# Low parts of the eight experts' weights: from GpSimd to VectorE, in thirds behind the routing tiles

**Profile.** How to read it: one execution, slowest core, us unless ns; L and a number is a source line. 1 busy time by engine, 2 the same in 40 slices (tenths; PEclk the granted TensorE clock), 3 DMA queues, 4 the chain that set the end, 5 groups by cost and what they waited for, 6 DMA issues and landing times. The chain is left out here.

```text
span 2182.5 us, 46637 instructions
## 1 busy us (share of the span) xinstructions
PE 1993.0 (91%) x13983; PEld 1732.2 (79%) x13983; DVE 1658.4 (76%) x4149; ACT 1436.0 (66%) x3594; POOL 894.2 (41%) x1609
## 2 busy tenths in 40 slices
PE   5999999999999974799999998999999968599997
PEld 4788888888888863588888887788888867488885
DVE  6787888878788755788888876888888857444668
ACT  3777777777777753588878874787888733245452
POOL 3434444444444320145454530444544423650506
PEclk8999999999999986899999999999999966899998
DMA  4001010000100008000000000000000021243635
GB/s 159 1 21 35 6 36 16 26 25 21 35 6 26 16 11 286 32 1 0 0 0 0 0 0 1 1 0 0 0 0 0 0 80 58 88 164 111 206 119 167
DMA packets 66378, 95.68 MB, mean 44 GB/s; under 512 B 7472, under 2 KB 56496, under 8 KB 66096
## 3 DMA queue, kind: packets, MB, share of 16 engines
q1 hardware_dynamic: 60080, 76.97, 10.9%
q0 software_dynamic: 6144, 16.79, 2.4%
HBM read 51.00 MB, written 38.54 MB: 41 GB/s over the span
## 5 line engine op out<-in xcount | busy, mean ns | idle before, releaser
L371 POOL TENSOR_SCALAR wa_prob<-wa_prob,wa_rinv 128x192 f32<-128x192 f32 x512 | 236.9, 478 | 419.4 <-DVE wa_rinv L555 419.2
L1104 ACT CAST la_pThi<-la_b_t 128x512 fp32r<-128x512 f32 x512 | 292.3, 588 | 141.1 <-PE la_b_t L1420 133.7
L1175 DVE TENSOR_TENSOR la_pTlo<-la_b_t,la_pThi 128x512 fp32r<-128x512 f32 x520 | 347.1, 685 | 43.3 <-ACT la_pThi L1104 40.4
L1043 POOL TENSOR_SCALAR la_prob<-la_prob,la_rinv,la_level 128x1024 f32<-128x1024 f32 x256 | 304.8, 1201 | 80.0 <-DVE la_rinv L1286 80.0
L1277 DVE TENSOR_REDUCE la_nmax<-la_b_s 128x1 f32<-128x1024 f32 x256 | 311.5, 1218 | 23.9 <-PE la_b_s L1409 23.9
L1420 PE MATMUL la_b_t<-la_ident,la_prob 128*128 128x128 f32 x2048 | 304.5, 277 | 11.1 <-DVE la_pTlo L1175 4.7
L1117 ACT ACTIVATE la_prob<-la_b_s,la_nmax 128x1024 f32<-128x1024 f32 x256 | 288.0, 1125 | 8.3 <-DVE la_nmax L1277 5.4
L1420 PEld LDWEIGHTS la_b_t<-la_ident,la_prob 128*128 128x128 f32 x2048 | 236.1, 142 | 63.9 <-DVE la_pTlo L1175 36.6
L1429 PE MATMUL la_b_o<-la_pThi,la_v_st 128*128 128x256 f32 x1024 | 271.3, 298 | 0.0
L1429 PE MATMUL la_b_o<-la_pTlo,la_v_st 128*128 128x256 f32 x1024 | 255.7, 283 | 0.0
L446 ACT ACTIVATE wa_prob<-wa_prob,wa_nmax 128x192 f32<-128x192 f32 x512 | 229.3, 452 | 9.5 <-DVE wa_nmax L547 7.2
(11 more groups left out here) (330 smaller groups left out, 5291.7 us busy)
## 6 DMA issues: line engine op xcount, KB each, us to landing
x_sorted<-la_zeros SPq DMA_DIRECT2D x10, 1024.0 KB, 11.7
ex_arena<-x_sorted SPq DMA_DIRECT2D x80, 128.0 KB, 2.5
y_sorted<-ex_arena SPq DMA_DIRECT2D x80, 128.0 KB, 2.0
ex_arena<-in_experts SPq DMA_DIRECT2D x9, 768.0 KB, 4.3
wa_xa<-in_x SPq DMA_DIRECT2D x8, 512.0 KB, 4.3
wa_v_st<-wa_v_st SPq DMA_DIRECT2D x16, 256.0 KB, 2.9
wa_xr<-in_x SPq DMA_DIRECT2D x8, 512.0 KB, 3.6
x_scratch<-wa_xr SPq DMA_DIRECT2D x8, 512.0 KB, 2.6
```

The source lines that it names most:

```text
L371: x = nc.gpsimd.tensor_scalar(p, p, rinv[:, r, hd:hd + 1], 1.0, ALU.mult, ALU.mult)
L1043: nc.gpsimd.tensor_scalar(p, p, rinv[:, h:h + 1], level[:, h, j:j + 1], ALU.mult, ALU.mult).then_inc(S["pn"], 1)
L1104: nc.scalar.copy(pT[0][:, 4 * j:4 * j + 4, h % 2, :], b_t[j % 2][:].rearrange("p (k n) -> p k n", k=4)).then_inc(S["thi"], 1)
L1175: return nc.vector.tensor_tensor(out, psum, hi.bitcast(F32), ALU.subtract)
```

**Old kernel.**

| what | before |
|---|---|
| time, median of 3 (range) | 2185.31 us (2183.66 to 2187.37) |
| the profiled execution | 2184.34 us, span 2182.5 us |
| TensorE / VectorE / ScalarE / GpSimd busy in the span | 91% / 76% / 66% / 41% |
| granted TensorE clock: mean / in each 8 us stretch of the routing pass, from 1776 to 1840 us | 0.953 / 0.50 |
| TensorE / VectorE / GpSimd busy, 1792 to 1800 us | 6.83 / 5.81 / 3.48 us of 8.00 |
| scaling of a tile, L1754, 32 times: least, median, most | 469, 476, 3216 ns |
| low part of x, L1759, 144 times: median | 424 ns |
| GpSimd's low part of an expert, L1718, 8 times: median | 3501 ns |
| load of one expert's weights, 768 KB, issue to landing: median | 4.3 us |

**Computes.**

```python
x = x + ga * attention(h)                    # windowed attention, 16 heads
# then, inside the second layer (latent attention first), for 4096 tokens of 256 numbers:
nx = _rmsnorm(X, g2)
xf = nx.reshape(-1, d)
logits = xf @ Wr.T + expert_bias             # 8 experts: the routing pass
rw = softmax(logits); topw, topi = top_k(rw, 2); topw = softmax(topw)
shared = _swiglu(xf, sW1, sW2, sW3)
# specialist: the same swiglu with eW1, eW3, eW2 of the token's two experts, weighted by topw
X + shared + specialist
```

**Modification.** GpSimd's loop over the eight experts is gone. VectorE makes the same low parts, each in three instructions of 128x512: for experts 0 to 6 one third behind `x_lo` of three tiles out of four, from tile 4 on, and for expert 7 all three behind the logits. The last third of each expert signals `wlo`.

```diff
-            for e in range(NE):
-                pool.wait_ge(S["whi"], e + 2)
-                nc.gpsimd.tensor_tensor(wx[1][:, e, :, :], staged(e + 1), wx[0][:, e, :, :].bitcast(F32),
-                                        ALU.subtract).then_inc(S["wlo"], 1)
-
...
+            def weights_lo(i, third):
+
+                rows = slice(KD * third, KD * third + KD)
+                dve.wait_ge(S["whi"], i + 1)
+                x = v.tensor_tensor(wx[1][:, i - 1, rows, :], staged(i)[:, rows, :], wx[0][:, i - 1, rows, :].bitcast(F32),
+                                    ALU.subtract)
+                if third == 2:
+                    x.then_inc(S["wlo"], 1)
+
...
                 if t + 2 < TT:
                     nx(t + 2)
                 x_lo(t)
+                if t >= 4 and t % 4 < 3:
+                    weights_lo(t // 4, t % 4)
             x_lo(TT)
             logits()
+            for third in range(3):
+                weights_lo(NE, third)
```

**Effect.** New time over old: 0.9952, so close to no change.

The kernel after takes 2176.06 us (median of 14 runs, 2171.34 to 2179.13), the kernel before in the same sessions 2186.14 us (14 runs, 2182.99 to 2195.71). The ratio is 0.9952, 95% interval [0.9943, 0.9961]: 10.5 us less, between 8.5 and 12.5 us.

The account below looks back on a forecast made before the run. TensorE was taken to bound the routing pass, at 1.62 us a tile. Savings of 10.8 + 1.5 less a cost of 0.7 gave 11.6 us, so 2173.7 us was predicted, 8 times in 10 between 2170.0 and 2177.0.

Parts of the forecast that it names:

- The pass, 10.8 us forecast: Routing pass: without GpSimd's low parts, seven stretches of 1.54 us that each hit a VectorE scaling go, saving 10.8 us.
- The thirds hidden in a margin of 0.07 us a tile: Routing pass: with a third at 0.6 to 0.65 us, a tile costs VectorE at most 1.55 us, under TensorE's 1.62: hidden.
- The logits' subtraction, 1.5 us forecast: Logits: GpSimd's eighth low part stretches VectorE's subtraction to 1.91 us, neighbours about 0.43; removing it saves another 1.5 us.
- The last expert's thirds, 0.7 us forecast: Behind the logits: three thirds, about 1.8 us, less some 1.1 us already spent waiting for exponentials, cost about 0.7 us.
- The sum: Whole kernel: 10.8 + 1.5 - 0.7 = 11.6 us saved, with all that follows the logits moving forward by that.
- The clock: Routing pass: the clock might rise if the pass is unbroken, taking off a few us more; chance one in eight.
- The strongest way to the other side: Routing pass: no third hidden, each delaying x's low part 0.64 us, 15.4 us against 12.3 saved; kernel near 2188 us.

**Why the prediction was nearly right, and which term was off.**

**The main cause.** The kernel became 10.5 us shorter because GpSimd's subtractions no longer hold VectorE up in the routing pass. In the kernel before, each of these 3.50 us instructions held up the VectorE instruction that followed it and that reads two operands from SBUF: the scaling of a tile, 0.48 us alone, lasted 3.21 us. The low part of x behind it was late for that, TensorE stood still, and four tiles took 8.02 us, not 6.48. The rows around the GpSimd instruction that ran from 1798.26 to 1801.76 us in the kernel before (start, us, engine, line, operation, what ended the idle time before it; PEld is TensorE loading its weights):

```profile
1798.49 0.43 DVE L1759 TENSOR_TENSOR ex_xTlo<-ex_b_x,ex_xThi 128x256 fp32r<-128x256 f32 x1 [0.83 <-ACT ex_xThi L1649]
1798.83 3.21 DVE L1754 SCALAR_TENSOR_TENSOR ex_xa<-x_resident,ex_rrms,ex_g 128x256 f32<-128x256 f32 x1
1801.96 0.41 DVE L1759 TENSOR_TENSOR ex_xTlo<-ex_b_x,ex_xThi 128x256 fp32r<-128x256 f32 x1
...
1802.43 0.50 PEld L1947 LDWEIGHTS ex_b_d<-ex_wrhi,ex_xThi 128*128 128x128 f32 x2 [1.57 <-DVE ex_xTlo L1759]
1802.43 0.59 PE L1947 MATMUL ex_b_d<-ex_wrhi,ex_xThi 128*128 128x8 f32 x2 [1.17 <-DVE ex_xTlo L1759]
```

The low part of x at 1798.49, with one operand in PSUM, takes its 0.43 us beside the running GpSimd. The scaling behind it ends only 0.28 us after GpSimd does, and the next low part of x, whose high part ScalarE had written by 1800.05 us, starts at 1801.96. (A VectorE reduction in the logits, with one operand, from SBUF, took its 0.42 us beside GpSimd's eighth instruction, so one SBUF operand alone was not held up.) TensorE's products waited 1.17 of the 1.54 us that four tiles lost. The other 0.37 us show in the six products behind the wait, 1.44 us in place of 1.07, as the loads of their weights had waited too, 1.57 us.

Two runs show the cause from both sides. With GpSimd's work kept and only the scaling moved to ScalarE (its factor g2 left out), four tiles took 6.48 us and the kernel 0.9945 of the time before. With the changed kernel's VectorE work kept and seven subtractions added on GpSimd that nobody reads, four tiles took 7.92 us and the ratio was 0.9999. So what GpSimd handed on, and when, did not set the length of the pass. The Trainium skill, "SBUF — State Buffer", section "Who interferes with whom", states this case: a VectorE instruction with two SBUF inputs contends with a GpSimd instruction that reads SBUF; the ports that they share are an exclusive lock, and the order of issue decides which of the two is blocked. The traces agree, with GpSimd first each time: 3.21 us and 2.72 us for such instructions, 0.42 us beside a running GpSimd for the one with an operand in PSUM.

**The pass, 10.8 us forecast.** Seven losses of 1.54 us, one for each scaling that was held up, were to go. The pass fell from 62.49 to 51.78 us, 10.7 us. This step held, mechanism and size.

**The thirds hidden in a margin of 0.07 us a tile.** The prediction had VectorE's work for a tile, a third included, just below TensorE's 1.62 us, so that the thirds would cost nothing. They were estimated at 0.6 to 0.65 us and took 0.68 us, so that the summed durations (0.68 + 0.48 + 0.42 = 1.58 us) nearly fill TensorE's 1.62 us. They are hidden all the same: without the low parts the pass took 51.77 us. The margin was larger than the sum of durations says, because consecutive VectorE instructions overlap (thirds at 1788.47 and scalings at 1789.07: 0.60 us from start to start), and VectorE still waited 0.18 us for ScalarE. With the whole low part in one 1.75 us instruction the margin was overrun and four tiles took 6.95 us, 0.47 us more; so some 0.60 us beyond a third were free in one gap (1.75 - 0.68 - 0.47), and the run with the unread subtractions leaves the same (2.72 - 0.68 - 1.44). What counts is the room within one tile, not the idle time over four. The step held, by a larger margin than the one it was argued from.

**The logits' subtraction, 1.5 us forecast.** The eighth GpSimd instruction held up a subtraction of VectorE's in the logits. It fell from 1.91 to 0.42 us, 1.49 us. Held.

**The last expert's thirds, 0.7 us forecast: mis-sized.** Their price was 1.09 us, measured by leaving the low parts out. The prediction took 1.1 us of waiting for the exponentials as free cover for 1.8 us of work. In the kernel before the wait was shorter:

```profile
1838.33 3.51 POOL L1718 TENSOR_TENSOR ex_wxlo<-ex_arena,ex_wxhi 128x1536 fp32r<-128x1536 f32 x1 [4.52 <-ACT ex_wxhi L1642]
...
1839.76 0.42 DVE L1794 TENSOR_REDUCE ex_top<-ex_lg 128x32 f32<-128x256 f32 x1
...
1840.21 1.91 DVE L1795 TENSOR_TENSOR ex_lg<-ex_lg,ex_top 128x256 f32<-128x256 f32 x1
...
1842.94 0.42 DVE L1759 TENSOR_TENSOR ex_xTlo<-ex_b_x,ex_xThi 128x256 fp32r<-128x256 f32 x1 [0.81 <-ACT ex_xThi L1649]
```

From the end of GpSimd's instruction (1841.84 us) to the next low part of x it is 1.1 us, but the stretched subtraction ended at 1842.12, and VectorE's idle time behind it was 0.81 us, spent on ScalarE's high part of x, which comes behind the exponentials. Without the low parts 0.75 us lay between the end of that subtraction and VectorE's next low part of x (1829.02 to 1829.77), with the thirds 1.85 us (1829.09 to 1830.94): 1.10 us more.

**The sum.** 10.7 + 1.5 - 1.1 = 11.1 us; the first scatter came 11.2 us sooner after the start of the pass (74.27 against 85.45 us), where 11.6 us were forecast. The prediction had all that follows move forward by as much: from the first scatter to the first transpose of the sorted blocks the traces have 47.05 us before and 46.90 after. The measured 10.5 us (8.5 to 12.5) agrees with 11.2, and it would have agreed with 11.6 too: the time alone does not show the mis-sized term, the traces do. The predicted 2173.7 us lies 2.4 us under the measured 2176.06: 0.8 us of it is that the kernel before stood at 2186.14 us in the longer series, not at 2185.31, 0.4 us is the mis-sized term, and the rest is within the interval.

**The clock.** The chance that an unbroken pass would raise the granted clock did not come about. Windows of the kernel after (length; busy us and count of TensorE, its weight loads, VectorE, ScalarE and GpSimd; granted clock, DMA share, GB/s):

```profile
1780.00:1790.00 10.00, 10.00 (x50) 10.00 (x51) 7.59 (x17) 4.75 (x8) 0.00 (x0) 0.50 0.25 79
1790.00:1800.00 10.00, 10.00 (x51) 10.00 (x52) 8.19 (x19) 4.09 (x8) 0.00 (x0) 0.50 0.28 85
```

TensorE is put down as busy the whole time, at 0.50, that is 1.2 GHz, up to the end of the pass.

**The strongest way to the other side** was that none of the thirds would be hidden, each of them delaying a low part of x. The 21 in the pass were hidden, by the waiting for ScalarE that was already there: without the low parts VectorE waited some 0.8 us there in each tile, with a third 0.2.

**What to carry to other kernels.**

An engine that nobody waits for can still hold up the critical path: where GpSimd and VectorE run at the same time, look for VectorE instructions with two SBUF operands whose durations jump, and compare least and most of one group rather than its mean. Moving such work to VectorE paid here even in one piece (the pass fell from 62.49 to 55.05 us), and more when it was cut to fit the gaps ahead of an existing wait (51.78 us); the gap of one tile is the measure (1.75 us in one gap cost 0.47 us a period, three pieces of 0.68 us cost nothing). The Trainium skill, "GPSIMD Engine Reference", section "Elementwise — side-by-side cycle accounting", has GpSimd take 1.96 times VectorE's time for an fp32 addition of two tensors; here it was 3.50 against 1.76 us for a 128x1536 subtraction, 1.99 times.

**What the hardware showed that was not expected.**

- Being shut out is not recorded as a wait. The scaling that GpSimd held up has no idle time before it and counts as 3.2 us busy; VectorE's busy time in the pass was some 19 us too high for its work. Only the spread of one group (469 to 3216 ns) gave it away.
- GpSimd's 128x1536 subtraction took 3.50 us with two different input tiles and 2.75 us when both inputs were the same tile. Why was not tried.
- TensorE, put down as busy without a gap from 1780 to 1828 us on routing products and transposes, stayed at a granted clock of 0.50. From 1860 to 1870 us, as fully busy in the records, on the shared expert's products, it ran at 1.00. So the recorded busy time alone does not tell the clock.
